# Grouped-query attention on 32-row tiles: scores and logits as plain fp32 products of four heads at a time, with the maxima carried beside q

### What is the reference?

```python
x = x + attn(layernorm(x), w_qkv, w_o)
x = x + ffn(layernorm(x))
x = x + attn(layernorm(x), wq | wk | wv, wo)
x = x + ffn(layernorm(x))

def attn(x, w_qkv, w_o):
    q, k, v = rope(x @ w_q), rope(x @ w_k), x @ w_v     # 32, 8, 8 heads of 16
    scores = where(causal, q @ k.T / 4, -inf)           # each k, v head serves 4 query heads
    return (softmax(scores) @ v) @ w_o

def ffn(x):
    logits = x @ gate_w.T                               # 8 experts
    w, sel = top_k(logits, 2); w = softmax(w)
    low = einsum('bsd,erd->ebsr', x, lora_A)            # rank 16
    return x @ base_w.T + base_b + 2 * einsum(low, lora_B, one_hot(sel) * w)
```

### What was edited?

- Four heads at a time: each key head, with its maximum and its mask rows, takes 32 rows of the array (16 for q or k, 1 for the maximum, 12 for the mask), and four products, one for each quarter of the rows and each into a bank of its own, stand for two products of 128 rows. Their operands are plain fp32, with no high and low parts. The scores contract 29 rows, the logits 17.
- The maximum of a query is written by VectorE into the free slot beside q, and q is transposed a second time with it (q_tl); the transposes of the maxima, their masked copies into QT and the high and low copies of q and k are gone. VectorE's maxima take 1024 columns a call, not 512.
- In the first layer q, k and v are plain fp32 products of the landed weights, with no split of these weights and of the tokens; q takes 512 columns a product. In the second layer the three fp32r products stay, at 512 columns for q.
- Rope reads PSUM directly, with the norm's scale in the same instruction, all on VectorE; the copies of q and k on ScalarE and q's cosines on GpSimd are gone.
- exp has a ring of 8 buffers of which four are used in turn, the products with V are as before, the mask of the diagonal blocks stays on GpSimd, four constants come in one transfer, 5 warming products are issued where 16 were, and order and banks of all engines are new.

```diff
...
+SLOT = HD
+MASK_W = 12
+SCORED = SLOT + 1 + MASK_W
...
+        WQ0 = sb("WQ0", [P, KC, QKV_W])
...
+        TF = sb("TF", [P, 2, KC, P])
         TH, TL = sb("TH", [P, 2, KC, P], F32R), sb("TL", [P, 2, KC, P], F32R)
-        Qf = sb("Qf", [P, ROPED])
-        Qs = sb("Qs", [P, ROPED])
-        Qr = sb("Qr", [P, ROPED])
-        QE = sb("QE", [P, 2, D // (2 * HD), P], F32R)
-        KE = sb("KE", [P, 2, KV // 2, P], F32R)
-        QT = sb("QT", [P, 2, 4, REP, P], F32R)
-        KD = sb("KD", [P, 3, 4, 2, P], F32R)
...
+        Rc, Rs = sb("Rc", [P, 2, ROPED]), sb("Rs", [P, 2, ROPED])
+        QE = sb("QE", [P, 2, 2, REP, 4, ROWS])
+        KE = sb("KE", [P, 2, 2, 4, ROWS])
+        QTs = sb("QTs", [P, 2, 2, REP, P])
+        QTl = sb("QTl", [P, 2, 2, REP, P])
+        KT = sb("KT", [P, 2, 2, 3, P])
+        V = sb("V", [P, 2, 2, KV, ROWS])
...
-        def split(k):
-            return (S["w_lo_dve"], k + 1) if k < ON_DVE else (S["w_lo_pool"], k - ON_DVE + 1)
+            if k < 2:
...
+        def cosines(e, s, cols, t):
             n = (cols.stop - cols.start) // HD
-            return e.tensor_tensor(pairs(Qr[:, cols]), pairs(Qf[:, cols]),
-                                   trig[:, s % 2, 0, :].unsqueeze(1).to_broadcast([P, n, HD]), ALU.mult)
-        def sines(e, s, cols, d):
...
+                                          rs[:, 0, s % 2:s % 2 + 1],
+                                          trig[:, s % 2, 0, :].unsqueeze(1).to_broadcast([P, n, HD]), ALU.mult,
+                                          ALU.mult)
+        def sines(e, s, cols, d, t):
             n = (cols.stop - cols.start) // HD
-            dst, src = (x[:, cols].rearrange("p (h d x) -> p h d x", d=HD // 2, x=2) for x in (Qs, Qf))
-            return e.tensor_tensor(dst[:, :, :, d], src[:, :, :, 1 - d],
-                                   trig[:, s % 2, 1, d:HD:2].unsqueeze(1).to_broadcast([P, n, HD // 2]), ALU.mult)
+            dst = Rs[:, s % 2, cols].rearrange("p (h d x) -> p h d x", d=HD // 2, x=2)
+            src = bank(t)[:, 0:HD * n].rearrange("p (h d x) -> p h d x", d=HD // 2, x=2)
+            return e.scalar_tensor_tensor(dst[:, :, :, d], src[:, :, :, 1 - d], rs[:, 0, s % 2:s % 2 + 1],
+                                          trig[:, s % 2, 1, d:HD:2].unsqueeze(1).to_broadcast([P, n, HD // 2]),
+                                          ALU.mult, ALU.mult)
...
+                    w.wait_ge(S["a_lo"], nth("a_lo", s, h))
+                    w.wait_ge(*low_done(QKV1 + h))
+                    for k in (2 * h, 2 * h + 1):
+                        ins = split_product(o, s, k, WQh[:, k, cols], WQl[:, k, cols], k == 0, k == KC - 1)
+                ins.then_inc(S["kv"], 1)
+            def q(s, k, t, *free):
+                released(free)
+                if s < 2:
+                    w.wait_ge(S["a_hi"], nth("a_hi", s, k // 2))
+                    w.wait_ge(S[f"w{2 + k}"], 16)
+                    ins = mm(bank(t), TF[:, s % 2, k, :], WQ0[:, k, 0:D], k == 0, k == KC - 1)
+                else:
+                    w.wait_ge(S["a_lo"], nth("a_lo", s, k // 2))
+                    w.wait_ge(*low_done(QKV1 + 2 + k))
+                    ins = split_product(bank(t), s, k, WQh[:, k, 0:D], WQl[:, k, 0:D], k == 0, k == KC - 1)
                 ins.then_inc(S["q"], 1)
...
+            def queries_t(kind, s, G, t):
+                for j in range(REP):
+                    ins = e.transpose(bank(t)[:, P * j:P * j + P],
+                                      QE[:, s % 2, G, j, :, :].rearrange("p c d -> p (c d)"), iden[:, :])
+                ins.then_inc(S[kind], 1)
...
+                released(free)
+                w.wait_ge(S["q_add"], nth("q_add", s))
...
+                w.wait_ge(S["qts"], nth("qts", s, G))
+                w.wait_ge(S["k_op"], nth("k_op", s))
+                i, L = s % 2, s // 2
+                if i:
+                    w.wait_ge(S["k_op"], nth("k_op", s - 1))
+                for j in (range(2 * u, 2 * u + 2) if i else range(REP)):
+                    for c in range(4):
+                        rows = slice(ROWS * c, ROWS * c + SCORED)
+                        o = bank((t0, t1)[c // 2] + c % 2)
+                        if i:
+                            ins = mm(o[:, 256 * (j % 2):256 * (j % 2) + 256], QTs[rows, i, G, j, :],
+                                     KT[rows, L, G, 1:3, :].rearrange("r b t -> r (b t)"), True, True)
+                        else:
+                            ins = mm(o[:, P * j:P * j + P], QTs[rows, i, G, j, :], KT[rows, L, G, 0, :], True, True)
                 ins.then_inc(S["scores"], 1)
-            def max_t(s, p, t, *free):
-                released(free)
-                w.wait_ge(S["maxima"], UNITS.index((s, p, 2 * (s % 2) + 1)) + 1)
-                e.transpose(bank(t)[:, 0:P], NM[:, s % 2, p, :], iden[:, :]).then_inc(S["max_t"], 1)
-            def logits(s, p, b, t, *free):
-                released(free)
-                w.wait_ge(S[f"max_rows_{s % 2}"], 4 * (s // 2) + p + 1)
-                for a in range(2):
-                    ins = mm(two(t)[:, 512 * a:512 * a + 512], KD[:, key_block(s, b), p, a, :],
-                             QT[:, s % 2, p, :, :].rearrange("r j t -> r (j t)"), True, True)
+            def q_tl(s, G, t, *free):
+                released(free)
+                for u in range(s % 2 + 1):
+                    for h in range(2):
+                        w.wait_ge(S["mx"], nth("mx", s, G, u, h))
+                queries_t("q_tl", s, G, t)
+            def logits(s, G, b, t0, t1, *free):
+                released(free)
+                w.wait_ge(S["qtl"], nth("qtl", s, G))
+                w.wait_ge(S["k_op"], nth("k_op", s - s % 2 + b))
+                for c in range(4):
+                    rows = slice(ROWS * c, ROWS * c + SLOT + 1)
+                    ins = mm(bank((t0, t1)[c // 2] + c % 2), KT[rows, s // 2, G, 2 * b, :],
+                             QTl[rows, s % 2, G, :, :].rearrange("r j t -> r (j t)"), True, True)
                 ins.then_inc(S["logits"], 1)
...
-            warm(5, 0); a_t(0, 0, 1); a_t(0, 1, 2); warm(2, 0); kv(0, 0, 1, ("a_lo", 1)); a_t(1, 0, 2, ("a_lo", 2))
...
+            a_t(1, 0, 0); a_t(1, 1, 1); q(1, 0, 0, ("a_hi", "10")); a_t(0, 1, 1, ("a_hi", "11")); warm(5, 7)
+            a_t(0, 0, 2); q(1, 1, 0); q(0, 0, 1, ("a_hi", "01")); kv(0, 0, 2, ("a_hi", "00")); q(0, 1, 1); kv(0, 1, 2)
...
+            def k_op(s, t):
+                w.wait_ge(S["k_t"], nth("k_t", s))
+                w.wait_ge(S["c_con"], 16)
+                keys = bank(t)[:, 0:2 * P].rearrange("r (g t) -> r g t", g=2)
+                if s % 2 == 0:
+                    e.activation(KT[:, s // 2, :, 1, :], keys, ACT.Copy, scale=unmasked)
+                copy(KT[:, s // 2, :, 2 * (s % 2), :], keys).then_inc(S["k_op"], 1)
...
+                copy(QTs[:, s % 2, G, :, :].rearrange("r j t -> r (j t)"), bank(t)).then_inc(S["qts"], 1)
...
+                    w.wait_ge(S["k_add"], nth("k_add", s - 2))
                 for d in range(2):
-                    sines(e, s, slice(D, ROPED), d).then_inc(S["k_sin"], 1)
-            def q_sin(s, c):
-                w.wait_ge(S["c_trig"], 16)
-                w.wait_ge(S["q_roped"], max(2 * s + c - 1, 0))
-                w.wait_ge(S["q_copy"], 2 * s + c + 1)
+                    sines(e, s, slice(D, ROPED), d, t)
+                cosines(e, s, slice(D, ROPED), t).then_inc(S["k_cs"], 1)
...
-            def maxima(s, p, jj, t):
...
-                    S["maxima"], 1)
...
+            def mx(s, G, u, h, t):
+                w.wait_ge(S["scores"], nth("scores", s, G, u))
+                w.wait_ge(S["q_ts"], nth("q_ts", s, G))
+                if s % 2:
+                    src = two(t).rearrange("q (c j t) -> q j c t", c=2, j=2)
+                    dst = QE[:, 1, G, 2 * u:2 * u + 2, 2 * h:2 * h + 2, SLOT]
+                else:
+                    src = two(t).rearrange("q (c j t) -> q j c t", c=2, j=REP)
+                    dst = QE[:, 0, G, :, 2 * h:2 * h + 2, SLOT]
+                e.tensor_reduce(dst, src, AX.X, ALU.max).then_inc(S["mx"], 1)
...
-            def q_cos(s, c):
-                w.wait_ge(S["c_trig"], 16)
-                w.wait_ge(S["q_hi"], max(2 * s + c - 1, 0))
-                w.wait_ge(S["q_lo"], max(2 * s + c - 1, 0))
-                w.wait_ge(S["q_copy"], 2 * s + c + 1)
-                cosines(e, s, slice(256 * c, 256 * c + 256)).then_inc(S["q_cos"], 1)
...
```

More of the change, by code:

```diff
@@ L36, with nth @@
 GW = LOW + E
-STEPS = 4
-RING = 6
+PLAIN = 6
+RING = 8
 LAND = 6
-OUTPUT, GATE, BASE, LAYER_1 = 6, 10, 14, 18
-KEYS = (0, 1, LAYER_1, LAYER_1 + 1)
-ON_DVE = 6
 EPS = 1e-5
[L49 to L54, removed]
+ORDER = {
[68 rows of a table added]
+}
+SEMS = ("x0 x1 c_iden c_con c_bias c_lowb out0 out1 nhalf idle_zero ones " + " ".join(ORDER) + " "
         + " ".join(f"w{k}" for k in range(28)))
-BLOCKS = [(s, p, b) for s in range(STEPS) for G in range(2) for b in range(s % 2, -1, -1) for p in (2 * G, 2 * G + 1)]
```

(135 more changed lines are left out.)

658 lines of the change are left out of this document (281 added, 377 removed), and 68 rows, old and new, of the table ORDER.

### Where does the old version spend its time?

How to read it: one execution, slowest core, us unless ns; L and a number is a source line. 1 busy time by engine, 2 the same in 40 slices (tenths; PEclk the granted TensorE clock), 3 DMA queues, 4 the chain that set the end, 5 groups by cost and what they waited for, 6 DMA issues and landing times.

```text
span 145.3 us, 2738 instructions; the slowest of 8 cores (141.5 to 145.3 us)
## 1 busy us (share of the span) xinstructions
PE 123.1 (85%) x708; PEld 92.0 (63%) x708; DVE 104.9 (72%) x234; ACT 87.3 (60%) x177; POOL 63.4 (44%) x74
## 2 busy tenths in 40 slices
PE   5905997499999999997579898996889999979890
PEld 4605997399867457485458697994446454858670
DVE  0319998986999972569848697679999845488652
ACT  0355828597999999944310249799799687111110
POOL 6202566420055979899499042213146250056000
PEclk9997799969999999999779999999999999999999
DMA  2794992510000353327000000000000000000003
GB/s 93 167 293 143 165 282 69 157 64 0 0 0 5 75 144 106 111 72 215 11 0 0 0 0 5 0 2 0 0 5 0 2 0 0 0 0 5 2 19 126
DMA packets 6430, 8.48 MB, mean 58 GB/s; under 512 B 1040, under 2 KB 3344, under 8 KB 6416
## 3 DMA queue, kind: packets, MB, share of 16 engines
q1 hardware_dynamic: 6416, 8.32, 21.1%
HBM read 7.79 MB, written 0.52 MB: 57 GB/s over the span
## 4 chain that ended last, share of the span: by engine, by line
PE 52%; DVE 18%; issue 11%; DMA 7%; ACT 5%; POOL 2%; SPq 1%; DVEq 1%; ACTq 0%; POOLq 0%
PE PP L239 41%; DVE Qs L193 6%; DMA X<-in_x 5%; PE PP L289 5%; DVE WQl L157 2%; PE PP L339 2%; DMA Land<-in_wqb 2%; POOL PT L872 2%; ACT PT L560 1%; PE PP L311 1%; PE PP L347 1%; DVE TL L641 1%; PE PP L282 1%; DVE Qr L695 1%; DVE gap L763 1%
## 5 line engine op out<-in xcount | busy, mean ns | idle before, releaser
L720 DVE TENSOR_REDUCE NM<-PP 128x2 f32<-128x512 f32 (+1 forms) x48 | 30.4, 683 | 2.9 <-PE PP L239 2.6
L872 POOL TENSOR_SCALAR_AFFINE_SELECT PT<-PT 128x1024 f32<-128x1024 f32 x16 | 17.3, 1093 | 26.0 <-ACT PT L560 26.0
L560 ACT ACTIVATE PT<-PP 128x1024 f32<-128x1024 f32 x24 | 23.8, 1025 | 3.0 <-PE PP L239 2.8
L239 PE MATMUL PP<-WQh,TH 128*128 128x256 f32 x48 | 15.0, 312 | 4.9 <-DVE TL L641 4.9
L239 PE MATMUL PP<-KD,QT 128*128 128x256 f32 (+1 forms) x64 | 17.9, 378 | 0.6 <-ACT QT L472 0.3
L472 ACT ACTIVATE TH<-PP 128x256 fp32r<-128x256 f32 x24 | 8.4, 383 | 14.9 <-PE PP L253 10.4
L239 PE MATMUL PP<-QT,KD 128*128 128x512 f32 x48 | 15.9, 420 | 0.1
L186 POOL TENSOR_TENSOR Qr<-Qf,trig 128x256 f32<-128x256 f32 x8 | 6.3, 793 | 19.3 <-ACT Qf L498 11.7
L239 PE MATMUL PP<-WQh,TL 128*128 128x256 f32 x48 | 14.0, 293 | 0.0
L239 PE MATMUL PP<-WQl,TH 128*128 128x256 f32 x48 | 13.9, 291 | 0.0
L239 PEld LDWEIGHTS PP<-KD,QT 128*128 128x128 f32 x64 | 11.0, 206 | 3.9 <-issue 3.0
(11 more groups left out here) (87 smaller groups left out, 287.1 us busy)
## 6 DMA issues: line engine op xcount, KB each, us to landing
Land<-in_wqa SPq DMA_DIRECT2D x6, 256.0 KB, 7.8
Land<-in_wqb SPq DMA_DIRECT2D x6, 256.0 KB, 2.7
Land<-in_woa SPq DMA_DIRECT2D x4, 256.0 KB, 4.2
Land<-in_wb SPq DMA_DIRECT2D x4, 256.0 KB, 3.2
Land<-in_wob SPq DMA_DIRECT2D x4, 256.0 KB, 3.0
X<-in_x SPq DMA_DIRECT2D x2, 256.0 KB, 5.5
out<-X SPq DMA_DIRECT2D x4, 128.0 KB, 1.7
Land<-in_wg SPq DMA_DIRECT2D x4, 68.0 KB, 4.4
```

Source lines behind the costliest of these rows:

```text
L239: return e.matmul(o, lhs, rhs, start=start, stop=stop, skip_group_check=True)
L560: e.activation(PT[:, n % RING, :], two(t), ACT.Exp, scale=HD ** -0.5).then_inc(S["probs"], 1)
L720: e.tensor_reduce(o, bank(t).rearrange("q (j a t) -> q j a t", j=reps, a=2), AX.X, ALU.max).then_inc(S["maxima"], 1)
L872: e.affine_select(out=blk, in_=blk, compare_op=ALU.is_ge, fill=0.0, base=0, pattern=[[0, 8], [1, P]], channel_multiplier=-1).then_inc(S["c ...
```

### What were the times without the change?

| engine | busy us | share | instructions |
|---|---|---|---|
| TensorE matmul (PE) | 123.1 | 85% | 708 |
| TensorE weight load (PEld) | 92.0 | 63% | 708 |
| VectorE (DVE) | 104.9 | 72% | 234 |
| ScalarE (ACT) | 87.3 | 60% | 177 |
| GpSimd (POOL) | 63.4 | 44% | 74 |
| chain that ended last | 145.3 | PE 52%, DVE 18%, issue 11%, DMA 7%, ACT 5% | |

### What happened to the run time?

Change in run time: +4.6%.

The changed kernel takes 152.86 us (median of 6 runs, 152.41 to 155.09) beside 146.32 us for the kernel before in the same measurement: slower, with a ratio of 1.0461 (95% interval 1.0391 to 1.0531). The profiled execution's span is 153.6 us on core 0.

What follows compares the result with a forecast made beforehand. Bound by VectorE's chain up to about 30 us, then TensorE, busy all 15.00 us from 30 to 45. The sum 145.8 - 5 - 3 - 6 = 131.8 us gave a forecast of 132 us, 8 in 10 between 123 and 143.

Steps and rivals of the forecast that it cites:

- 5 us before the first scores: Start of the kernel: dropping the weight split and the high and low copies of q and k takes 5 us off.
- 3 us in the same place of layer 1: Before the first scores of layer 1, where the split products stay: 3 us off.
- Quarters of the rows overlap: Attention: products on row quarters overlap like those on column quarters, 1.03 us a call; 12 logits calls cost 12.4 us, before 15.9.
- The way to the other side that was named: Attention: row quarters do not overlap, 74 us more, about 195 us; slower by over 1% had chance 0.11.
- 3 us for each layer: Attention of each layer: cheaper logits, no transposes of the maxima or maxima rows; 3 us off each, 6 in the sum.
- the second transposes' wait: Attention: some of the gain goes to waiting for the second transposes; no size of its own.

### Why was the prediction wrong?

**Main cause.** The kernel is slower because TensorE waits more, and does more, in layer 1. From the first scores of that layer to the end the changed kernel takes 60.9 us on each of its eight cores and the kernel before 53.5, with the clock at full in both; up to that mark the changed kernel is 0.9 us ahead (88.6 against 89.5 us, median of the cores). Of the 7.4 us, 2.2 are projections of step 3, the second block of tokens in layer 1, that only moved behind the mark, 3.8 are idle time of TensorE, and the rest is other work of its own. With the moved projections set aside, 5.2 us are lost behind the mark and 1.3 ahead of it. Its waits for maxima in this stretch rose from 0.7 to 2.8 us: a call of scores now holds four of the eight banks of PSUM and hands VectorE 1024 columns a maximum, so the two engines take turns, and the maxima's part of the chain of waits rose from 1.06 to 8.65 us on core 4.

How much of this is shown: with the clock held up by five warming products, letting each maximum read half of its columns took the stretch from 61.0 to 58.8 us and the kernel from 150.3 to 148.0. So about 2 us are the maxima. With the 2.2 us of moved projections set aside, the stretch is then still 3.1 us longer than before. In the trace these are waits for the copies of the transposed q (1.4 us, 0.3 before) and of the heads (1.0 us, new) and some more busy time; since the order of all calls, their banks, the second transposes of q and the size of the calls changed together, and no run has smaller calls or the old order, their cause stays open.

Two more prices lie ahead of the mark. Putting five warming products into the waits of layer 0 gave back 2.6 us (152.9 to 150.3), and loading first the x that is worked first gave 1.8 us more (150.3 to 148.5). Together with the 2.3 us of the half maxima that is 6.7 us, against a loss of 6.5, but it is no account of the loss: the last two were not run together, and the gains that the change did bring are missing from it. The clock in particular does not set the two kernels apart. The kernel before has a mean granted clock of 0.964 to 0.988, the changed one 0.951 to 0.977, and with the warming products, at 0.994 and more, the changed one was still 4.2 us slower.

**"5 us before the first scores".** The prediction took 5 us off the start, for the weight split and the copies that go. They did go, and VectorE fell from 13.97 to 8.00 us between 15 and 30 us. But the first scores came 1.0 us earlier (28.5 against 29.6 us, median of the cores), not 5. TensorE was now busy for all of those 15 us. A plain fp32 projection of 512 columns costs 0.86 us (6.88 us for six of them and four of half the width), and the three fp32r products in its place take 0.23 us each; the prediction said that it costs more and did not count it. Another 2.3 us were the five warming products, issued at 15.4 us when the weights of q had all landed (13.2 us); no run leaves them out. Nor did the prediction look at which block of tokens is taken first: block 1, whose x is sixth in the queue of transfers, so that the first projection started at 12.9 us against 11.3.

**"3 us in the same place of layer 1".** On core 4 the first scores of step 2, the first block of tokens in layer 1, start at 88.6 us, 1.6 earlier than before, but with 2.2 us of step 3's projections still to do, and those of step 3 start at 103.5 against 98.6. So nothing was gained there. What follows took 45.9 us to the end, against 45.0.

**"Quarters of the rows overlap".** Right: 1.14 us a call, 1.03 us expected. The way to the other side that was named, no overlap and about 195 us (131.8 and the 74 us it gives make 206), did not come.

**"3 us for each layer" of the attention: the step that failed.** The prediction took 3 us off for the attention of each layer; in layer 1, from its first scores to the end, it became 5.2 us more (60.9 against 53.5 us, less the 2.2 us moved). The 3 us were taken from busy records, 15.9 us of logits, 17.9 us of scores and 4.6 us of transposed maxima that seemed to become 25 us. The prediction warned that records of split products overlap their fill and used them all the same. Counted from one start to the next on core 4, scores, logits and transposes of the maxima cost TensorE 29.4 us before and 28.2 us after, or 26.3 us with the clock held by warming products: at most 3.1 us to gain in both layers together, half of the 6 us taken. And even this gain did not arrive. With scores and logits as single fp32r products, 13 us less again, the kernel took 154.3 us, though there the clock fell further (0.865 to 0.919 in the mean), so that this run does not give the price of the passes at full clock. What ended last was the wait for the maxima, the copies and the banks, which the prediction gave a clause ("the second transposes' wait") and no size.

**What it did not have at all: the clock.** The kernel before had warming products where its own gaps were, and the changed one had new gaps elsewhere, four of 0.45 to 0.84 us, with none in them. The same logits call took 1.14 us ahead of them and 2.09 us behind. That was worth 2.6 us and would not have changed the sign. In the kernel before the six warming products of that stage were not even needed: without them it took 145.3 us, 0.5% less.

### What carries over to other kernels?

When a change makes each call larger, count the buffers that a call holds, not only its time: here, at half of PSUM a call, producer and consumer took turns, and halving the reader's work brought 2.3 us where its part of the chain was 8.6. Cut both kernels at the same piece of work and compare the stretches on every core before naming a cause: here 5.2 of the 6.5 us lay behind the first scores of layer 1, while the eye was drawn to the half clock in layer 0, which the kernel before had elsewhere. Price matmuls from one start to the next in a stretch without gaps: the busy records of scores, logits and transposed maxima added up to 38.4 us, the starts to 29.4. And where TensorE waits several times in a row, look at the granted clock right behind it: here shorter products made the kernel 1.4 us slower, and useless ones 2.6 us faster.

### What did the runs show of the hardware that was not expected?

- Four plain fp32 products on quarters of the rows, each of 512 columns into a bank of its own, take 1.14 us together with contractions of 17 rows; the same amount of columns on quarters of the columns takes 1.06 us. With 29 rows in place of 17 it is 1.15 us.
- Four gaps with 2.5 us of idling in all, between 31 and 37 us, were followed on all eight cores by the lower level: the granted clock is 0.72 on average over the 12 us from 34 to 46 us.
- With less work TensorE had a lower clock: with 13 us less of scores and logits the mean granted clock of the slowest core was 0.865, against 0.977 on most cores of the changed kernel, and the same products with V cost 16.1 us in place of 12.9.
